# Float32 attention scores as three matmuls of rounded parts and rests, with a float32 copy kept for the values

### What is the reference?

```python
def attn(x, Wk, Wq, Wv):           # x is the normalised input, (4, 1024, 128)
    K = einsum('btc,kc->btk', x, Wk)
    Q = einsum('btc,kc->btk', x, Wq)
    V = einsum('btc,kc->btk', x, Wv)
    scores = einsum('bqc,bkc->bqk', Q, K) / sqrt(C)
    scores = where(causal, scores, -inf)
    return einsum('bqk,bkc->bqc', softmax(scores), V)
x = x + attn(layernorm(x), Wk, Wq, Wv)
x = x + ffn(layernorm(x), ...)     # shared experts plus the two best of eight
```

### What does the change do?

The transposed input is now kept three times: as float32 in one buffer xT (for the values), and as a part rounded to float32r (xTh) and the float32r rest xT - xTh (xTl), in two buffers each. The query products are kept as a rounded part and a rest (yTh, yTl), and so is m (m_h, m_l). A score, and a query product of every batch but the first, is the sum of three matmuls in the same PSUM bank: rest by rounded, rounded by rest, rounded by rounded. ScalarE makes the rounded parts and VectorE subtracts to make the rests (`fill_rest`). To make room, hs lies in prob and pT, esil in xT, and the two sets of yb in xn and xrow.

```diff
--- before.py
+++ after.py
@@ -4,6 +4,7 @@
 from concourse import mybir
 
 F32 = mybir.dt.float32
+F32R = mybir.dt.float32r
 BF16 = mybir.dt.bfloat16
 I32 = mybir.dt.int32
 U32 = mybir.dt.uint32
@@ -81,6 +82,8 @@
         router_t = smalls[:, 3 * C:3 * C + E]
         bias_row = smalls[0:1, 3 * C + E:3 * C + E + GT * E]
         m_t = sb("m_t", [P, C])
+        m_h = sb("m_h", [P, C], F32R)
+        m_l = sb("m_l", [P, C], F32R)
         ident = sb("ident", [P, P])
         ident_b = sb("ident_b", [P, P], BF16)
         ones_b = sb("ones_b", [P, P], BF16)
@@ -102,8 +105,12 @@
         mhalf = sb("mhalf", [P, GT + TB])
         shift = [sb(f"shift{n}", [P, TB]) for n in range(2)]
         xn = sb("xn", [P, TB, C])
-        xT = [sb(f"xT{n}", [P, T]) for n in range(2)]
-        yT = [sb(f"yT{n}", [P, T]) for n in range(2)]
+
+        xT = sb("xT", [P, T])
+        xTh = [sb(f"xTh{n}", [P, T], F32R) for n in range(2)]
+        xTl = [sb(f"xTl{n}", [P, T], F32R) for n in range(2)]
+        yTh = [sb(f"yTh{n}", [P, T], F32R) for n in range(2)]
+        yTl = [sb(f"yTl{n}", [P, T], F32R) for n in range(2)]
         v_sb = [sb(f"v_sb{n}", [P, TB, VW]) for n in range(2)]
         prob = [sb(f"prob{n}", [P, T]) for n in range(2)]
         pT = [sb(f"pT{n}", [P, T]) for n in range(2)]
@@ -125,7 +132,8 @@
         pos = sb("pos", [P, NG, KTOP * GT], I32)
 
         sil = [sb(f"sil{n}", [P, 512]) for n in range(2)]
-        hs = [sb(f"hs{n}", [P, 4, 512]) for n in range(2)]
+
+        hs = [[a[:, h * 512:h * 512 + 512] for a in (prob, pT)[n] for h in range(2)] for n in range(2)]
 
         padpos = sb("padpos", [1, E], I32)
         t8 = [sb(f"t8_{n}", [1, E]) for n in range(3)]
@@ -145,14 +153,15 @@
         ids = sb("ids", [P, SLOTS], I32)
         wts = sb("wts", [P, SLOTS])
         gT = [sb(f"gT{n}", [P, 2 * P]) for n in range(2)]
-        esil = [sb(f"esil{n}", [P, 512]) for n in range(2)]
+        esil = [xT[:, n * 512:n * 512 + 512] for n in range(2)]
         ehid = [sb(f"ehid{n}", [P, 512]) for n in range(2)]
         ehT = [sb(f"ehT{n}", [P, 512]) for n in range(2)]
         yrow = [sb(f"yrow{n}", [P, 2, C]) for n in range(2)]
         yid = [sb(f"yid{n}", [P, 2], I32) for n in range(2)]
 
-        yb = [[sb(f"yb{n}", [P, GT, C]) for n in range(NG - 2)] + [xn[:, h * GT:h * GT + GT, :] for h in range(2)],
-              [a[:, h * 512:h * 512 + 512].rearrange("p (t c) -> p t c", c=C) for a in (*prob, *pT) for h in range(2)]]
+        takers = [xn] + [a for row in xrow for a in row]
+        takers = [a[:, h * GT:h * GT + GT, 0:C] for a in takers for h in range(2)]
+        yb = [takers[0:NG], takers[NG:2 * NG]]
 
         ps = ctx.enter_context(nc.psum_tensor("ps", [P, 8 * 512], F32))
 
@@ -225,7 +234,7 @@
 
         S = {n: sem("s_" + n) for n in (
             "pool own passed ident const ids "
-            "mm mt st1 pow1 norm1d shift1 norm1 fill fo score nmax prob pT pTout pv x2 "
+            "mm mt mh ml xThi xTlo yTlo st1 pow1 norm1d shift1 norm1 fill fo score nmax prob pT pTout pv x2 "
             "st2 pow2 norm2 t2 t2o row1 lg rt1 gap tanh rk rt2 "
             "gu silu mul dn addb "
             "padpos tabr tab tx xhi emeta eh esilu emul eth ehT ey eyout yid ysent yall fin").split()}
@@ -386,9 +395,13 @@
             def fill_out(b, f):
                 after(act, "fill", 6 * b + f)
                 src = bank((5, 7, 0, 2, 1, 4)[f] if b == 0 else 5)
-                if f < 4:
-                    dst = (xT, yT)[f // 2][b % 2][:, f % 2 * 512:f % 2 * 512 + 512]
-                    act.activation(dst, src, ACT.Copy).then_inc(S["fo"], 1)
+                c = slice(f % 2 * 512, f % 2 * 512 + 512)
+                if f < 2:
+                    act.activation(xT[:, c], src, ACT.Copy).then_inc(S["fo"], 1)
+                    after(act, "fo", 6 * b + f)
+                    act.activation(xTh[b % 2][:, c], xT[:, c], ACT.Copy).then_inc(S["xThi"], 1)
+                elif f < 4:
+                    act.activation(yTh[b % 2][:, c], src, ACT.Copy).then_inc(S["fo"], 1)
                 else:
                     dst = v_sb[b % 2][:, f % 2 * 4:f % 2 * 4 + 4, 0:C]
                     act.activation(dst, src.rearrange("p (t c) -> p t c", c=C), ACT.Copy).then_inc(S["fo"], 1)
@@ -436,6 +449,8 @@
             act.activation(m_t[:], bank(6, C), ACT.Copy, scale=SCALE).then_inc(S["mt"], 1)
             for f in range(6):
                 fill_out(0, f)
+            after(act, "mt", 0)
+            act.activation(m_h[:], m_t[:], ACT.Copy).then_inc(S["mh"], 1)
             for n in range(NA):
                 b, k = n // TB, n % TB
                 more = b + 1 < B
@@ -534,6 +549,17 @@
                 ve.scalar_tensor_tensor(out=shift[b % 2][:], in0=mv[:, :, 0], scalar=-1.0, in1=rstd_of(b), op0=ALU.mult,
                                         op1=ALU.mult).then_inc(S["shift1"], 1)
 
+            def fill_rest(b, f):
+
+                src = bank((0, 2)[f % 2] if b == 0 else 5)
+                c = slice(f % 2 * 512, f % 2 * 512 + 512)
+                if f < 2:
+                    after(ve, "xThi", 2 * b + f)
+                    ve.tensor_tensor(xTl[b % 2][:, c], xT[:, c], xTh[b % 2][:, c].bitcast(F32), ALU.subtract).then_inc(S["xTlo"], 1)
+                else:
+                    after(ve, "fo", 6 * b + f)
+                    ve.tensor_tensor(yTl[b % 2][:, c], src, yTh[b % 2][:, c].bitcast(F32), ALU.subtract).then_inc(S["yTlo"], 1)
+
             def row_max(n):
                 i, k = ORDER[n % TB], n % TB
                 after(ve, "score", n)
@@ -607,8 +633,13 @@
                 for t in range(4 * h, 4 * h + 4):
                     ve.tensor_scalar(xn[:, t, :], x_all[:, t, :], mv[:, t, 0:1], rstd1[:, 0, t:t + 1],
                                      ALU.subtract, ALU.mult).then_inc(S["norm1d"], 1)
+            fill_rest(0, 0)
+            fill_rest(0, 1)
             ve.wait_ge(s_x[1], 16)
-            stats_1(1, 0, TB)
+            stats_1(1, 0, 4)
+            fill_rest(0, 2)
+            stats_1(1, 4, TB)
+            fill_rest(0, 3)
             aggr_1(0, TB)
             ve.tensor_scalar(veps1[:, 1, :], mv[:, :, 1], EPS, None, ALU.add).then_inc(S["st1"], 1)
             ve.wait_ge(S["const"], 1)
@@ -616,6 +647,8 @@
             row_max(0)
             after(ve, "pow1", 2)
             shift_1(1)
+            after(ve, "mh", 0)
+            ve.tensor_tensor(m_l[:], m_t[:], m_h[:].bitcast(F32), ALU.subtract).then_inc(S["ml"], 1)
 
             for n in range(NA):
                 b, k = n // TB, n % TB
@@ -645,12 +678,14 @@
                         stats_1(b + 2, 4, TB)
                     if k == 6:
                         shift_1(b + 2)
+                if b + 1 < B and 2 <= k < 6:
+                    fill_rest(b + 1, k - 2)
 
             def mul(g, u):
                 n = 4 * g + u
                 after(ve, "silu", n)
                 after(ve, "gu", 2 * n + 1)
-                ve.tensor_tensor(hs[g % 2][:, u, :], sil[n % 2][:], bank(unit_banks(n)[1]), ALU.mult).then_inc(S["mul"], 1)
+                ve.tensor_tensor(hs[g % 2][u], sil[n % 2][:], bank(unit_banks(n)[1]), ALU.mult).then_inc(S["mul"], 1)
 
             def add_shared(g):
                 after(ve, "dn", g)
@@ -805,11 +840,21 @@
         def _(pe):
             credit(pe, "tx", "eh", "eth", "ey")
 
+            def product(dst, a_hi, a_lo, b_hi, b_lo, stop=True):
+
+                pe.matmul(dst, a_lo, b_hi, start=True, stop=False)
+                pe.matmul(dst, a_hi, b_lo, start=False, stop=False)
+                return pe.matmul(dst, a_hi, b_hi, start=False, stop=stop)
+
             def fill(b, f):
                 dst = bank((5, 7, 0, 2, 1, 4)[f] if b == 0 else 5)
-                xb = xT[b % 2]
+                half = slice(f % 2 * 512, f % 2 * 512 + 512)
                 if b:
                     after(pe, "fo", 6 * b + f - 1)
+                    if 2 <= f < 4:
+                        after(pe, "xTlo", 2 * b + f - 2)
+                    if 3 <= f < 5:
+                        after(pe, "yTlo", 2 * b + f - 3)
                 if f < 2:
                     if b == 0:
                         after(pe, "norm1d", 4 * f + 3)
@@ -820,11 +865,14 @@
                 elif f < 4:
                     if b == 0:
                         after(pe, "fo", f - 2)
-                    last = pe.matmul(dst, m_t[:], xb[:, f % 2 * 512:f % 2 * 512 + 512], start=True, stop=True)
+                        last = pe.matmul(dst, m_t[:], xT[:, half], start=True, stop=True)
+                    else:
+                        after(pe, "ml", 0)
+                        last = product(dst, m_h[:], m_l[:], xTh[b % 2][:, half], xTl[b % 2][:, half])
                 else:
                     for j in range(4):
                         c = slice((f % 2 * 4 + j) * P, (f % 2 * 4 + j + 1) * P)
-                        last = pe.matmul(dst[:, j * P:(j + 1) * P], xb[:, c], wv_t, start=True, stop=True)
```

(7 more changed lines are left out.)

### What did one profiled run look like?

How to read it: one execution, slowest core, us unless ns; L and a number is a source line. 1 busy time by engine, 2 the same in 40 slices (tenths; PEclk the granted TensorE clock), 3 DMA queues, 4 the chain that set the end, 5 groups by cost and what they waited for, 6 DMA issues and landing times.

```text
span 356.7 us, 7416 instructions
## 1 busy us (share of the span) xinstructions
PE 328.2 (92%) x1882; PEld 229.5 (64%) x1883; DVE 181.5 (51%) x691; ACT 149.8 (42%) x303; POOL 151.1 (42%) x179
## 2 busy tenths in 40 slices
PE   2989998989898887899987999999999999999995
PEld 1667775877695775466554576677667766656664
DVE  5454586557458664646421444444344344345455
ACT  1665664568364453322212444444444444332220
POOL 5201036466374755763000265666556555640000
PEclk9999999999999999999998999999999999999999
DMA  7940001011010101122001222322232322109913
GB/s 209 422 130 2 3 7 53 9 53 32 30 39 23 54 30 39 45 76 75 17 0 31 61 74 74 84 79 73 83 85 71 87 72 67 37 7 273 284 32 118
DMA packets 34324, 27.12 MB, mean 76 GB/s; under 512 B 4210, under 2 KB 31988, under 8 KB 34176
## 3 DMA queue, kind: packets, MB, share of 16 engines
q1 hardware_dynamic: 29952, 18.40, 18.6%
q0 software_dynamic: 4352, 8.47, 6.9%
HBM read 15.23 MB, written 12.14 MB: 77 GB/s over the span
## 4 chain that ended last, share of the span: by engine, by line
PE 74%; DVE 15%; ACT 3%; issue 3%; POOL 2%; DMA 1%; SPq 0%; DVEq 0%; POOLq 0%
PE ps L997 17%; PE ps L936 13%; PE ps L1017 9%; PE ps L945 7%; PE ps L868 7%; PE ps L1005 4%; PE ps L855 3%; PE ps L841 3%; PE ps L823 2%; PE ps L987 2%; PE ps L887 2%; ACT prob L406 2%; POOL rstd L348 2%; DVE x_all L551 2%; DVE nmax L540 1%
## 5 line engine op out<-in xcount | busy, mean ns | idle before, releaser
L362 POOL DMA_INDIRECT ybuf<-yrow,yid x72 | 70.5, 978 | 82.8 <-DVE yrow L749 71.2
L341 POOL DMA_INDIRECT xbuf<-xrow,pos x64 | 62.3, 973 | 21.1 <-issue 19.6
L997 PE MATMUL ps<-w_sb,gT 128*128 x144 | 69.7, 607 | 0.8 <-ACT gT L487 0.6
L936 PE MATMUL ps<-x2T,w_sb 128*128 128x512 f32 x128 | 58.3, 597 | 3.7 <-DVE hs L653 3.6
L738 DVE TENSOR_TENSOR ehid<-esil,ps 128x512 f32<-128x512 f32 x36 | 24.8, 688 | 62.1 <-ACT esil L493 62.1
L493 ACT ACTIVATE esil<-ps 128x512 f32<-128x512 f32 x36 | 21.5, 597 | 51.1 <-PE ps L997 51.1
L465 ACT ACTIVATE sil<-ps 128x512 f32<-128x512 f32 x32 | 19.0, 596 | 55.8 <-PE ps L936 55.8
L936 PEld LDWEIGHTS ps<-x2T,w_sb 128*128 128x128 f32 x128 | 23.0, 190 | 28.8 <-issue 22.0
L1017 PE MATMUL ps<-w_sb,ehT 128*128 x288 | 38.0, 275 | 0.0
L868 PE MATMUL ps<-v_sb,pT 128*128 128x129 f32 x288 | 37.7, 276 | 0.0
L997 PEld LDWEIGHTS ps<-w_sb,gT 128*128 128x128 f32 x144 | 25.0, 194 | 19.0 <-issue 19.0
(11 more groups left out here) (118 smaller groups left out, 420.2 us busy)
## 6 DMA issues: line engine op xcount, KB each, us to landing
xg<-xbuf SPq DMA_DIRECT2D x72, 65.0 KB, 1.9
w_sb<-wall SPq DMA_DIRECT2D x1, 3072.0 KB, 13.2
out<-x_all SPq DMA_DIRECT2D x8, 256.0 KB, 2.4
x_all<-x SPq DMA_DIRECT2D x3, 512.0 KB, 7.3
yb<-ybuf SPq DMA_DIRECT2D x6, 256.0 KB, 5.2
ybuf<-yrow,yid POOLq DMA_INDIRECT x72, 2.4
xbuf<-padrow SPq DMA_DIRECT2D x16, 65.0 KB, 7.9
xbuf<-xrow,pos POOLq DMA_INDIRECT x64, 2.3
```

Of the source, the lines that this page charges most:

```text
L341: pl.indirect_dma_start(out=xbuf, out_offset=bass.IndirectOffsetOnAxis(ap=pos[:, g, n:n + 1], axis=0), in_=xrow[k][b][:, tile, :], in_offs ...
L362: pl.indirect_dma_start(out=ybuf, out_offset=bass.IndirectOffsetOnAxis(ap=yid[par][:, k:k + 1], axis=0), in_=yrow[par][:, k, :], in_offset ...
L936: pe.matmul(bank(bk), w_sb[:, u // 2, c:c + P], x2T[:, g * GT:(g + 1) * GT, :].rearrange("p t c -> p (t c)"), start=True, stop=True).then_ ...
L997: last = pe.matmul(bank(2 + 2 * par + k), gT[par][:, k * P:(k + 1) * P], w, start=True, stop=True)
```

### How long did it take before?

| | |
|---|---|
| time, median of three | 360.49 us (358.88 to 360.98) |
| time of the profiled execution | 358.47 us |
| its span in the profile | 356.7 us |
| TensorE matmul (PE) busy | 328.2 us, 92% |
| weight loads (PEld) busy | 229.5 us, 64% |
| VectorE (DVE) busy | 181.5 us, 51% |
| ScalarE (ACT) busy | 149.8 us, 42% |
| GpSimd (POOL) busy | 151.1 us, 42% |
| chain of waits that ended last | PE 74%, DVE 15%, ACT 3%, issue 3%, POOL 2% |

### What did the forecast say?

The prediction took TensorE to bound the attention stage: 7.4 us saved there, 3 us given back for VectorE's added work and the head, so -4.4 us and 356.1 us, range 351.5 to 363.0.

### What happened to the run time?

The edit cost 4.2% of the run time.

The changed kernel takes 376.00 us (median of four, 373.8 to 376.17) against 360.65 us before: a ratio of 1.042 with an interval of 1.0376 to 1.0464. It is 4.2% slower, some 15 us.

What follows compares the result with a forecast made beforehand.

Steps and rivals of the forecast that it cites:

- A rounded matmul is one pass: Attention-stage scores and query products: a rounded matmul takes one pass, so three cost 1.28 ns a column instead of 1.7.
- TensorE saves 7.4 us: Attention stage: 7.2 us saved on wide score matmuls, 1.1 lost at 128 columns, 1.3 saved on six query products.
- the terms of the sum: TensorE savings each: 0.21, 0.16, 0.1 us for scores of 512, 384, 256 columns, 0.2 per query product; loss at 128.
- TensorE sets the time of the stage: Attention stage: TensorE, busy 27.44 to 28.27 of each 30 us, sets the time, so the end moves with it.
- The subtractions run beside TensorE and cost 0.5 us a batch: Attention batches: added copies and subtractions, 2.7 us of VectorE a batch, run beside TensorE; 0.5 us a batch charged.
- The shared buffers wait for readers long done: nothing: Buffers shared after the change: their earlier readers are long done, so waiting for them costs nothing.
- 1 us for the head: Start of the attention stage: scores now wait for copy and subtraction, charged at 1 us.
- The strongest way to the slow side: Scores and query products: two passes per rounded matmul, six instead of four, about 379 us; slower overall given 0.20.

### Why was the prediction wrong?

The forecast was 356.1 us, faster by 1.2%; the kernel became 4.2% slower. The main cause: TensorE's next fill must wait until VectorE has taken the rest from the shared PSUM bank, and VectorE does that last in its row step, behind aggregates and routing. In the profile TensorE waits 9.1 us for it, and in two of the three batches that have the wait (0, 1 and 2 of the four, 0 to 3, each batch preparing the next) its clock falls to half for some microseconds, behind the longest wait of 2.79 us to 0.55 over 3.8 us of work. With the same instructions and the subtraction moved ahead of the adding of the row, the ratio fell from 1.042 to 1.014; with the order untouched but the subtraction fed from an SBUF copy, so that TensorE waits for ScalarE alone, it fell to 1.011. Without this wait the kernel is thus still slower than before and not faster: the saving on TensorE, the second step that failed, hardly reached the time.

Point by point:

- "A rounded matmul is one pass": right by its time. It leaves one record, and 512 columns take 0.23 us from start to start. The Trainium skill, page "FP8 and Floating Point Precision", section "TensorE Precision Notes", says that true FP32 takes four passes and lists a reduced-precision read of FP32 beside it; the trace agrees with the four passes, at about 0.87 us for 512 float32 columns and 0.23 us for the rounded ones.
- "TensorE saves 7.4 us": the size was off. Three of 512 columns took 0.79 us and not 0.66, since the first of the three starts the second only after 0.32 us. In the last batch (3), which has no fills, TensorE's busy time fell by 1.2 us (22.76 to 21.53) where the terms of the sum give 1.5. In the batches 1 and 2 of the kernel with the subtraction early, both at full clock, it fell by 1.3 and 0.9 us (29.94 to 28.65, 29.62 to 28.68) where the terms give 1.9 each.
- "TensorE sets the time of the stage", drawn from its busy share of 92%: this step failed for a saving of this kind. Of the 1.2 us saved in the last batch, 0.2 us reached the time (24.88 to 24.66 us); the rest became longer waits for VectorE's routing results and ScalarE's copies. With one float32 matmul in place of the three, the kernel with the subtraction early took 364.1 us against 363.1, and with the subtraction late 372.9 us, a ratio of 1.041 against 1.042, there with a mean clock of 0.977 to 0.986 against 0.968 in most runs. With the clock taken out by an estimate (span times mean granted clock) the exchange is worth about 2 us in either pair, and not 7.4. The share of busy time said that TensorE is seldom idle, not that a shorter matmul lets the next one start earlier.
- "The subtractions run beside TensorE and cost 0.5 us a batch": this is the step that cost most, 2.8 to 3.2 hundredths, 10 to 11 us. It priced VectorE's work and not its place. For the work the price was about right: with the subtractions cut to 8 of 512 columns in the batches 1 and 2, and the early place, these batches were 0.5 and 0.4 us shorter, and the ratio was 1.015 against 1.014, the same within the error. The place is what was missed: with the same short subtractions at the end of the row step TensorE still waited 2.3 and 1.7 us in these batches, and with full ones 3.2 and 2.6 us. The prediction read that the next row maximum would come later, but not that the change adds a wait on TensorE, `after(pe, "yTlo", ...)` ahead of the fills 3 and 4, whose release lies behind the finished row of the same step. "The shared buffers wait for readers long done: nothing" holds for the buffers that the experts take over (their part of the kernel takes 166.4 us for 166.8), and not for PSUM bank 5, to which the change gave VectorE as a second reader.
- "1 us for the head": too small. Batch 1 starts 4.0 us later than before (43.7 for 39.7 us), with 3.2 us of waits for the subtraction in batch 0; with the subtraction early it still starts 2.5 us later, of which 1.6 us is an estimate for the low clock there (0.06 x 26.5).
- The clock was not in the sum. It was 1.00 in every batch before. In the changed kernel the stretch behind a wait of 2.79 us ran at 0.55, and over the batches 1 and 2 the granted clock was 0.95 and 0.91: 0.05 x 37.1 + 0.09 x 37.7 = 5.3 us of the 10.0 us that they lost, an estimate from these rows that holds as far as TensorE was busy in them. The Trainium skill, page "TensorE: Matmul & The Clock Gate", section "What's actually happening", says that the throttled state is the default and that activity releases it; this agrees with the drop after idle time and the return during work, though not each idle time of the same length was followed by a drop. The float32r matmuls are not what lowers it: with the subtraction early and all of them in place batches 1 to 3 ran at 1.00, and with none of them and the subtraction late batch 0 ran at 0.94 and batch 1 at 0.95.
- The strongest way to the slow side was put at 379 us, by way of two passes for a rounded matmul. A time near it came out, but that mechanism did not.

What stays open: with the wait gone the kernel is still 1.1% to 1.4% slower than before. In the profile of the one with the early subtraction, the first three batches are 3.1 us longer than before (92.7 for 89.7 us), TensorE idle 5.0 us more and busy 1.9 us less; and from the last row of attention to the experts it takes 1.9 us more, with a clock of 0.97. VectorE's time for the subtractions is about 0.9 us of it in two batches, by the kernel with subtractions of 8 columns. The low clock is, by estimate, 1.6 us in batch 0 and 1.8 us in the stretch from 133.1 to 155.0 us (0.08 x 21.9); against that, the part from the experts' loop on is 1.6 us shorter, at 1.00 where it had 0.99 before. The longer chains through copy and subtraction are left, and were only argued. The low clock in the stretch ahead of the experts came in the changed kernel and in five of the six experiments; in the one with short subtractions at the end of the row step it did not come, and why was not tried; nor was why a low clock follows one idle time and not another.

### To carry to other kernels

When a change puts a new reader on a shared PSUM bank, find the instruction that now waits for this reader, and read in the reader's own queue what stands before it; the reader's duration says nothing about that wait. Put work that frees a buffer where its engine would wait anyway. And before counting a saving on the busiest engine, look in its cleanest stage for what it waits for: with 92% busy, 1.2 us saved still became only 0.2 us of time.

### What was not expected of the hardware?

- Behind a wait of 2.8 us TensorE's clock was halved for most of the next 3.8 us of full work, which lost about 1.7 us (0.45 x 3.81). The same stretch of program, behind waits of 2.11 and 2.10 us in two kernels, was once granted 1.00 (36.9 to 41.0 us, the values in 1.13 us) and once 0.61 (37.6 to 42.0 us, the values in 1.87 us). With the subtraction early there was a stretch of 0.50 from 20.9 to 24.2 us, behind idle times of 1.32 and 0.45 us, and from 133.1 to 155.0 us the mean was 0.92.
- The weight load of a float32r matmul leaves one record of about 190 ns, like each of the two of a float32 matmul, and three narrow matmuls of 128 columns took 0.28 us behind a wide float32r matmul and 0.37 us behind other work.
- VectorE wrote a float32r rest from PSUM and ScalarE a rounded part at the prices of float32: 0.68 and 0.60 us for 512 columns.
